# A selective scan's step size made one step earlier in the software pipeline of a twelve-stage decoder

### Which function is being tuned?

```python
def _L2_attn_ref(x, W_in, b_in, W_dt1, b_dt1, W_dt2, b_dt2, A, D):
    ...
    BC = x @ W_in + b_in
    Bm, Cm = (BC[..., :N], BC[..., N:])
    dt = jax.nn.softplus((x @ W_dt1 + b_dt1) @ W_dt2 + b_dt2)
    dt = jnp.clip(dt, 1e-07, 1000000.0)
    tmp = A * dt[..., None]
    A_bar = jnp.exp(tmp)
    B_barX = jnp.expm1(tmp) / tmp * dt[..., None] * Bm[:, :, None, :] * x[..., None]
    ...
    _, h = jax.lax.associative_scan(combine, (A_bar, B_barX), axis=1)
    return jnp.sum(h * Cm[:, :, None, :], axis=-1) + D * x
...
x = _layernorm(x + _L1_ffn_ref(x, L1_ffn_w_gate, L1_ffn_w_up, L1_ffn_w_down), axis=-1)
x = _layernorm(x + _L2_attn_ref(x, L2_attn_W_in, L2_attn_b_in, L2_attn_W_dt1, L2_attn_b_dt1, L2_attn_W_dt2, L2_attn_b_dt2, L2_attn_A, L2_attn_D), axis=-1)
```

### Which lines change?

The series and the softplus of a batch are issued one step earlier (`SCAN_SERIES` -6 to -7, `SCAN_DT` -2 to -3). POOL's three parts now hold 3, 2 and 2 of the seven pairs of operations, all behind the `gains` of their step. On DVE `feed` comes ahead of `scan_softplus`, and `scan_states` comes at the first step. On ACT the first `scaled` and `decays` move from the head of the stage into the loop, and the exponential of batch 0 and the copy of batch 1's turned x move into L1f's loop, behind the Silu of batch 6.

```diff
--- before.py
+++ after.py
@@ -205,7 +205,7 @@
 PAIRS = 8
 LATE_PAIRS = 8 * 8 - 4
 W_X_AT, W_V_AT, W_Y_AT, W_LAST = -5, -4, 4, 5
-SCAN_X, SCAN_PROJECT, SCAN_STEP_SIZE, SCAN_U, SCAN_SERIES, SCAN_DT, SCAN_Y, SCAN_DONE = -11, -10, -9, -8, -6, -2, 5, 7
+SCAN_X, SCAN_PROJECT, SCAN_STEP_SIZE, SCAN_U, SCAN_SERIES, SCAN_DT, SCAN_Y, SCAN_DONE = -11, -10, -9, -8, -7, -3, 5, 7
 SCAN_FIRST, SCAN_LAST = -6, 4 * 8 + 4
 X_AT, CAP_AT = -8, -3
 TURN_X_AT, TURN_ROT_AT = -16, -18
@@ -783,14 +783,11 @@
                 for t in range(SCAN_FIRST, SCAN_LAST):
                     if (b := due(t, SCAN_Y + 1, 4)) is not None:
                         root(b)
-                    if b := due(t, SCAN_SERIES + 3, 4):
-                        powers(b, (3,))
                     if 0 <= t + 1 < 4 * B:
                         gains(t + 1)
-                    if b := due(t, SCAN_SERIES + 1, 4):
-                        powers(b, (15, 13, 11))
-                    if b := due(t, SCAN_SERIES + 2, 4):
-                        powers(b, (9, 7, 5))
+                    for part, ks in enumerate(((15, 13, 11), (9, 7), (5, 3))):
+                        if b := due(t, SCAN_SERIES + 1 + part, 4):
+                            powers(b, ks)
 
             def twice(i):
                 if i >= 2:
@@ -2108,8 +2105,9 @@
                         scan_turned_x(0)
                     elif b == 4:
                         scan_projected(0)
-                scan_turned_x(1)
-                scan_small_exponential(0)
+                    elif b == 6:
+                        scan_small_exponential(0)
+                        scan_turned_x(1)
 
             def L2a():
                 n = "L2a"
@@ -2143,8 +2141,6 @@
                 act.wait_ge(*loaded(n))
                 act.wait_ge(sem(f"{n}_Aready"), 1)
                 act.wait_ge(sem("y"), before(n, "y"))
-                scaled(0)
-                decays(0)
                 for t in range(SCAN_FIRST, SCAN_LAST):
                     if (b := due(t, SCAN_X, 4)) is not None:
                         scan_turned_x(b)
@@ -2152,9 +2148,9 @@
                         scan_projected(b)
                     if (b := due(t, SCAN_U, 4)) is not None:
                         scan_small_exponential(b)
-                    if 0 < t + 2 < 4 * B:
+                    if 0 <= t + 2 < 4 * B:
                         decays(t + 2)
-                    if 0 < t + 3 < 4 * B:
+                    if 0 <= t + 3 < 4 * B:
                         scaled(t + 3)
 
             def L3a():
@@ -2918,12 +2914,12 @@
                         norm(b)
                     if (b := due(t, SCAN_Y, 4)) is not None:
                         residual(b)
+                    if 0 <= t + 1 < 4 * B:
+                        feed(t + 1)
+                    if t == SCAN_FIRST:
+                        scan_states()
                     if b := due(t, SCAN_DT, 4):
                         scan_softplus(b)
-                    if 0 <= t + 1 < 4 * B:
-                        feed(t + 1)
-                    if t == SCAN_FIRST + 2:
-                        scan_states()
                     if 0 <= t < 4 * B:
                         scan(t)
                     if (b := due(t, SCAN_STEP_SIZE, 4)) is not None:
```

### What did one profiled run look like?

The page is one execution under the profiler, slowest core; times in us unless marked ns, Lnnn a source line. Parts: engine busy times, 40 slices in busy tenths (PEclk is TensorE's granted clock), DMA queues, the critical chain, the costliest instruction groups (busy, mean ns, idle before and its releaser), DMA issues.

```text
span 2047.1 us, 34378 instructions
## 1 busy us (share of the span) xinstructions
PE 1639.0 (80%) x12457; PEld 1170.7 (57%) x12460; DVE 1370.5 (67%) x3067; ACT 1096.9 (54%) x2271; POOL 756.4 (37%) x878
## 2 busy tenths in 40 slices
PE   6588870828999788968978889998989997888864
PEld 5344440617888555646757667765558974545532
DVE  3567742137777799468888757768974456478876
ACT  4488840206677477357777435545764441147643
POOL 2244435077888212347878501220000010101138
PEclk9799965869999999978787799999999997979985
DMA  2200010110000000000000010000000000000000
GB/s 88 99 12 11 6 52 19 43 33 17 1 1 1 1 2 2 4 36 1 1 1 1 6 52 2 2 2 11 2 1 1 1 16 1 16 1 2 2 1 21
DMA packets 10423, 29.27 MB, mean 14 GB/s; under 512 B 2113, under 2 KB 6663, under 8 KB 9361
## 3 DMA queue, kind: packets, MB, share of 16 engines
q1 hardware_dynamic: 8210, 24.98, 3.4%
q0 software_dynamic: 2048, 2.12, 0.4%
HBM read 23.92 MB, written 5.24 MB: 14 GB/s over the span
## 4 chain that ended last, share of the span: by engine, by line
PE 39%; POOL 18%; DVE 15%; issue 9%; ACT 4%; DMA 0%; POOLq 0%; DVEq 0%; ACTq 0%
PE PS L1139 5%; PE PS L1221 4%; DVE negmax L2392 4%; PE PS L1281 3%; POOL big L738 3%; PE PS L1476 3%; PE PS L1487 3%; POOL big L757 3%; POOL big L726 2%; POOL big L734 2%; POOL xs L769 2%; PE PS L1722 2%; DVE QS L2452 1%; PE PS L1303 1%; PE PS L1196 1%
## 5 line engine op out<-in xcount | busy, mean ns | idle before, releaser
L1922 ACT ACTIVATE big<-PS 128x1024 f32<-128x1024 f32 (+1 forms) x256 | 248.2, 971 | 136.8 <-PE PS L1232 136.3
L2392 DVE TENSOR_REDUCE negmax<-PS 128x4 f32<-128x1024 f32 x192 | 234.6, 1222 | 42.7 <-PE PS L1221 41.3
L630 POOL TENSOR_TENSOR rstd<-veps,mhalf 128x2 f32<-128x2 f32 x80 | 57.8, 722 | 397.4 <-DVE veps L2270 396.3
L1221 PE MATMUL PS<-KS,QS 32*128 32x256 f32 (+1 forms) x1152 | 134.3, 319 | 48.3 <-DVE negmax L2392 42.1
L1221 PEld LDWEIGHTS PS<-KS,QS 32*128 32x128 f32 x1152 | 86.2, 188 | 124.3 <-DVE negmax L2392 89.6
L1281 PE MATMUL PS<-big,V 128*32 128x256 f32 (+1 forms) x2048 | 134.6, 381 | 0.0
L1232 PE MATMUL PS<-QS,KS 32*128 32x256 f32 (+1 forms) x1152 | 133.0, 318 | 1.4 <-ACT big L1922 1.4
L656 POOL TENSOR_TENSOR res<-resb,XB 128x256 f32<-128x256 f32 x24 | 17.4, 725 | 301.0 <-ACT resb L1992 301.0
L1978 ACT ACTIVATE KS<-PS,NB,W 128x256 fp32r<-128x256 f32 x160 | 81.6, 561 | 76.9 <-PE PS L1139 48.0
L1978 ACT ACTIVATE QS<-PS,NB,W 128x256 fp32r<-128x256 f32 x160 | 81.6, 561 | 41.1 <-PE PS L1139 41.1
L1139 PE MATMUL PS<-xT,W 128*128 128x256 f32 x320 | 89.5, 404 | 14.1 <-ACT xT L1961 11.3
(11 more groups left out here) (415 smaller groups left out, 4609.5 us busy)
## 6 DMA issues: line engine op xcount, KB each, us to landing
W<-in_wpack SPq DMA_DIRECT2D x1, 4180.0 KB, 13.6
W<-in_wpack SPq DMA_DIRECT2D x1, 2836.5 KB, 9.2
W<-in_wpack SPq DMA_DIRECT2D x1, 2560.0 KB, 8.5
W<-in_wpack SPq DMA_DIRECT2D x3, 772.0 KB, 5.2
mask_i<-in_mask SPq DMA_DIRECT2D x8, 256.0 KB, 2.8
W<-in_wpack SPq DMA_DIRECT2D x1, 1798.0 KB, 6.8
x_tok<-in_x SPq DMA_DIRECT2D x1, 1024.0 KB, 4.8
ctxT<-in_ctx SPq DMA_DIRECT2D x1, 1024.0 KB, 6.9
```

What stands on the lines that cost most here:

```text
L1221: mm = nc.tensor.matmul(PS[:, MAXB[half], o], QS[r, bm % 2, tm, j * P:(j + 1) * P], KS[r, bm % 2, tm, k], start=not a.causal, stop=last)
L1922: nc.scalar.activation(PX[:, T % 2, 2 * p:2 * p + 2, 0:cols], PS[:, exp_banks(g)[0]:exp_banks(g)[0] + 2, 0:cols], ACT.Exp, scale=a.scale). ...
L2392: ins = nc.vector.tensor_reduce(negmax[:, h:h + 2, :].rearrange("p h j -> p (h j)"), banks.rearrange("p h (j k) -> p (h j) k", j=2), AX.X, ...
```

### How fast was the old version?

| | |
|---|---|
| median of 3 runs | 2048.86 us (2045.21 to 2049.55) |
| profiled execution | 2048.86 us |
| its span | 2047.1 us, mean granted TensorE clock 0.884 |
| busy: PE, PEld | 1639.0 us, 1170.7 us |
| busy: DVE, ACT, POOL | 1370.5 us, 1096.9 us, 756.4 us |
| stage L2a, first to last scan | starts at 914.9 us and at 1165.0 us |
| 1028.7 to 1062.5, busy PE, DVE, ACT, POOL | 27.1, 27.8, 24.3, 26.5 us of 33.8 |

### What happened to the run time?

The edit cost 0.6% of the run time.

The changed kernel is slower: the ratio of its times to those of the kernel before is 1.006, 95% interval 1.0041 to 1.008, over 15 runs of each. On the 2048.86 us from which the prediction started that is 12.3 us, so about 2061 us; the medians were 2068.0 us (2055.73 to 2071.28) beside 2051.62 us (2045.21 to 2062.88).

The account below looks back on a forecast made before the run. It took stage L2a's loop of DVE's ratio, POOL's series and DVE's softplus to set the pace. 2048.9 us + 5 for six rounds + 2 for the start, less a little run to run, gave about 2055 us, range 2040 to 2064.

Parts of the forecast that it names:

- The start: Start of stage L2a: first scaled tile and first decays on ACT now stand behind batch 1's exponential, costing 2 us.
- The round: Stage L2a, one batch's softplus to the next, 33.81 us: grows 0.8 to 1.0 us, six rounds, about +5 us.
- a third gain product: POOL in each L2a round: series ends behind one more gain, 2.32 us beside no scan, about 2.5 with its memset.
- a stretched ratio operation: DVE in each round: first ratio operation no longer meets a POOL gain that stretched it to 1.25 us; saves some 0.8.
- small work: Each L2a round: a root on POOL and the moments of a batch come onto the path, for 0.3 us.
- The other side: Stage L2a: loop not closed by POOL, extra distance removes DVE's 2.52 us wait in seven batches; about 2031 us; faster 0.24.

Follow-up runs that it names:

- the two kernels with ACT's first work put back: Changed kernel with all of ACT's program as in the kernel before: 2053.8 us, ratio 0.9996; with only first scaled and first decays put back: 2052.36 us, ratio 0.9976.

### Why the prediction held in direction and range, and where its split was wrong

The forecast was 2055 us, slower, with a range of 2040 to 2064 us. That is 6 us more than before; the ratio of 1.006 makes it 12.3 us, about 2061 us. The time is inside the range, at twice the step that was forecast.

**Main cause.** In the changed stage, the scan, the kernel lost 7.2 us, mainly because ACT's program now has batch 1's exponential ahead of the first scaled tile and the first decays. ACT waits 9.61 us in front of that exponential, while both operations could run: the first scaled from the start of this wait, the first decays from 5.3 us before its end. The first scan comes 5.9 us later (27.6 against 21.7 us behind batch 0's softplus). With these two operations alone put back at the head of ACT's stage, the first scan stood at 21.7 us, the stage was 6.5 us shorter, and the kernel's ratio to the one before was 0.9976 (0.9941 to 1.001), no difference clear of noise, beside 1.006 (1.0041 to 1.008) for the whole change. The other way round, the kernel before with ACT's part of the change alone had its first scan at 27.3 us, a stage 5.0 us longer and a ratio of 1.0057 (1.0032 to 1.0082).

**The start was mis-sized.** The prediction saw that the two operations leave a stretch in which ACT otherwise waited, and put 2 us on it; it measured 5.9 us. It counted ACT's work and not what would stand ahead of that work: the exponential waits for batch 1's bias on DVE, then comes a table load of 1.28 us, and batch 2's projection adds a wait of 4.08 us before the decays. DVE makes 16 constants in 3.3 us ahead of that bias, but they took the place of a second, superfluous run of batch 0's ratio (3.1 us), which the kernel before made in the first step of its loop. With ACT's part alone in the kernel before, where that ratio still stood there, the exponential began 6.4 us behind batch 0's softplus, against 6.7 us in the changed kernel.

**The round came out nearly as forecast.** The prediction said that the loop from softplus over ratio and series to the next softplus is closed, that the earlier order puts a third gain product on POOL into it (2.32 to 2.5 us) and takes one feed (1.21 us) and a stretched ratio operation (0.8 us) out, with 0.3 us of small work coming in, and that a round grows by 0.8 to 1.0 us. These terms add up to 0.6 to 0.8 us, not to 0.8 to 1.0. The rounds went from 33.92 to 34.65 us, by 0.7 us, and the first ratio operation from 1.25 to 0.42 us, as it had said. That the loop runs through POOL's series is shown by leaving out two of its seven pairs: the round fell by 2.4 us, to 32.2 us. The price of the third gain shows in one round alone: with that gain moved behind the series, the time from the softplus of batch 2 to the next fell from 34.54 to 32.01 us. In later rounds DVE's wait for the series fell as well, from 4.70 to 2.26 us, but the round by only 0.4 us, as two gains in a row then held up two softplus operations.

**A term was left out.** The softplus of batch 1 also comes a step earlier; the prediction said of its series that it was not waited for, and gave it nothing. With ACT's two operations put back it came 29.7 us behind that of batch 0, not 35.2 us, a gain of 5.5 us, once. It pays for nearly all that the six rounds lose in that kernel (4.8 us) and a longer end of the stage (1.4 us): the shifted series with ACT's first work in its old place costs 0.7 us. In the changed kernel the late start swallowed this gain (35.5 us). Its 7.2 us are 0.3 us up to the softplus of batch 1, 5.3 us in the six rounds and 1.6 us at the end. So the sum of 5 us for the rounds and 2 us for the start came near to what the stage lost by luck in its second part: the start cost 3.9 us more than it was given, the end 1.6 us for which there was no term, and the gain of 5.5 us, which had no term either, made up for both.

**The other side fell.** The strongest way to a faster kernel was that a further step of distance takes away DVE's wait of 2.52 us before the softplus, for about 2031 us. The wait grew to 4.70 us. A wait inside a closed loop doesn't shrink when its producer starts earlier, since the producer itself waits for the loop.

**What stays open.** The times differ by 12.3 us, the stage by 7.2, and 5.1 us are missing; the prediction had no term for them. They may lie in how often a kernel has one of the longer executions. By count, nine of 15 against one of 15, times 11 us, is 5.9 us, so the size would fit. Whether the change makes them more frequent is not shown. The changed kernel had eight of 10 above 2066 us when it was run again, and the kernel before with ACT's part alone six of 10; the two kernels with ACT's first work put back had one and two of 10. But two more kernels with ACT's new order, the one with the third gain moved and the one with the shorter series, had only three and two of 10 that lay as far above their shorter ones, and the kernel before itself, with one of 15 at first, had 10 of 31 and seven of 19 above 2059 us beside the later runs. Nor do they lie in one place: of the two long executions that were profiled, one spent 12.4 us more in stage L3a, the other 3.3 us more there and some 7 us more behind it.

### What carries over to other kernels?

Before work is issued earlier in a software pipeline, follow it round: if its input comes from its own last result, the distance in steps buys nothing, and what counts is which operations the new order puts between the two. In a program that runs in order, an operation that waits must not stand ahead of work that is ready; the first pass, in which nothing is buffered yet, deserves its own order, and an edit that makes a loop uniform can cost what the special case had hidden. Where two engines hold each other up, moving work off the chain can bring it back as a collision.

### What did the runs show of the hardware?

**DVE and POOL hold each other up by whole operations.** A softplus operation of DVE with two SBUF inputs took 0.42 us beside an idle POOL and 2.60 us when it began 0.04 us behind a gain of POOL, and a small operation of POOL took 0.40 us alone and 2.44 us when it began 0.05 us behind DVE's scan. The feed, with one input in PSUM, took 1.21 us either way. The Trainium skill, "SBUF — State Buffer", section "Who interferes with whom", says that a DVE instruction with two SBUF inputs contends with a GpSimd instruction that reads SBUF, that the lock on the port pair they share is exclusive, and that the order of issue decides who blocks. These figures agree, and the kernel with the third gain moved paid for it twice.

**A table load in a wait is free.** Each took 1.28 us. The Trainium skill, "ScalarE: Activation LUTs", section "What ACT_TABLE_LOAD costs", gives about 1283 ns, and this trace agrees. The same section of the Trainium skill adds a drain of about 1380 ns to every switch to another set; in this trace the Exp began 1.29 us after the start of its load (902.89 and 904.18 us), and the load 0.02 us after the operation before it had ended, so no drain shows. Between the Silu, and ahead of the first decays, the loads stood where ACT would have waited. They put one Silu off by 1.0 us and moved nothing on DVE: its product with that Silu began 6.97 us after the Silu before in both kernels. Ahead of batch 1's exponential the load was on the chain.

**PE, busy all the time, ran at half clock in one execution and at full clock in another.** The same 20 us of stage L3a (each third line), in two profiled executions of the changed kernel (busy us of PE, PEld, DVE, ACT, POOL, then the granted clock; first a stretch 60 us earlier, then the one just ahead, then this one):

```profile
1702.50:1722.50 20.00, 11.81 (x106) 5.60 (x100) 18.11 (x16) 5.03 (x8) 0.00 (x0) 0.66 0.00 1
1742.50:1762.50 20.00, 18.47 (x102) 12.56 (x101) 9.08 (x17) 1.65 (x4) 1.02 (x1) 1.00 0.00 1
1762.50:1782.50 20.00, 20.00 (x102) 12.80 (x102) 10.06 (x25) 1.65 (x4) 1.01 (x1) 1.00 0.00 0
```

```profile
1699.60:1719.60 20.00, 11.15 (x108) 4.63 (x102) 19.03 (x17) 5.01 (x8) 0.00 (x0) 0.79 0.00 1
1739.60:1759.60 20.00, 18.47 (x99) 12.07 (x97) 9.08 (x17) 1.65 (x4) 1.02 (x1) 0.98 0.00 1
1759.60:1779.60 20.00, 20.00 (x59) 13.30 (x59) 5.69 (x13) 0.00 (x0) 1.01 (x1) 0.50 0.00 0
```

PE is busy 20.00 of 20 us in both last lines, at a granted clock of 1.00 (2.4 GHz) and of 0.50 (1.2 GHz), and gets 102 or 59 matmuls done. What it did in the 20 us ahead is alike, 18.47 us busy. 20 us at half clock do the work of 10, which is most of the 11.3 us between the two executions. Why the clock fell in one of them, these rows do not show.
